# Moving the nine offset-convolution taps of a turn behind the sums of its first and second window pair

**Profiler page.** One profiled execution on the slowest core, in us unless ns is written; L12 is line 12 of the kernel. 1 busy time (PEld: TensorE's weight loads), 2 busy tenths in 40 slices (PEclk: granted clock), 3 DMA queues, 4 the chain that ended last, 5 costly groups with the idle time before them and its releaser, 6 DMA issues.

```text
span 6810.3 us, 154383 instructions
## 1 busy us (share of the span) xinstructions
PE 4694.4 (69%) x62060; PEld 2603.1 (38%) x62061; DVE 4301.5 (63%) x5672; ACT 2602.5 (38%) x4591; POOL 4391.9 (64%) x4258
## 2 busy tenths in 40 slices
PE   2344368887888788878887888788888888882100
PEld 2232234444444444444444444444444444442000
DVE  3545467777777777777777777777777773442221
ACT  1111134444444444444444444444444443441001
POOL 2777777777777777777777777777777760000530
PEclk8555579997999799978997998789989987886555
DMA  3122122212221222122212221212221110004127
GB/s 106 28 56 59 33 58 61 63 37 62 60 60 40 64 59 60 41 65 54 60 45 65 54 60 45 65 48 60 51 52 36 36 33 24 6 7 165 53 64 225
DMA packets 339324, 394.85 MB, mean 58 GB/s; under 512 B 78296, under 2 KB 213848, under 8 KB 337240
## 3 DMA queue, kind: packets, MB, share of 16 engines
q1 hardware_dynamic: 202968, 241.20, 11.8%
q0 software_dynamic: 135680, 143.93, 9.3%
HBM read 231.15 MB, written 152.11 MB: 56 GB/s over the span
## 4 chain that ended last, share of the span: by engine, by line
PE 39%; POOL 17%; DVE 16%; issue 10%; DVEq 6%; DMA 5%; ACT 5%; PEldq 1%; SPq 1%; ACTq 0%; PEld 0%; POOLq 0%
POOL big L561 15%; PE ps L1395 11%; PE ps L1406 7%; PE ps L1415 5%; PE ps L1429 4%; PE ps L1302 3%; PE ps L1333 2%; POOL big L582 2%; DVEq L993 2%; ACT big L711 2%; PE ps L1381 2%; DVE big L1020 2%; ACT big L692 2%; DVE big L992 2%; DVE big L986 1%
## 5 line engine op out<-in xcount | busy, mean ns | idle before, releaser
L561 POOL DMA_INDIRECT big<-kv_table,big x4096 | 4242.1, 1036 | 1354.2 <-issue 1244.0
L1395 PE MATMUL ps<-big,cst 32*64 32x256 f32 x18432 | 968.6, 430 | 294.7 <-ACT big L692 137.0
L1020 DVE TENSOR_TENSOR big<-big,ps 128x512 f32<-128x512 f32 x1152 | 722.9, 683 | 663.8 <-PE ps L1395 660.1
L692 ACT ACTIVATE big<-ps 128x512 f32<-128x512 f32 x1152 | 605.1, 597 | 1083.6 <-PE ps L1395 1079.9
L1395 PEld LDWEIGHTS ps<-big,cst 32*64 32x64 f32 x18432 | 515.3, 146 | 868.0 <-issue 812.6
L1406 PE MATMUL ps<-big,wgt 128*128 128x512 f32 x1152 | 719.2, 715 | 1.6 <-issue 1.6
L644 ACT ACTIVATE big<-big 128x1024 f32<-128x1024 f32 x256 | 270.6, 1057 | 909.0 <-DVE big L986 908.9
L1415 PE MATMUL ps<-big,wgt 128*128 128x512 f32 x1152 | 539.9, 616 | 31.8 <-DVE gm L862 22.3
L956 DVE TENSOR_TENSOR big<-big 128x1024 f32<-128x1024 f32 x256 | 314.0, 1227 | 349.8 <-DMA big<-kv_table,big 329.9
L1429 PE MATMUL ps<-big 64*32 64x144 f32 x16384 | 400.0, 332 | 119.5 <-DVE big L1029 70.1
L1343 PE MATMUL ps<-cst,big 128*128 128x128 f32 x2048 | 327.0, 312 | 217.4 <-ACT big L644 217.2
(11 more groups left out here) (151 smaller groups left out, 6503.8 us busy)
## 6 DMA issues: line engine op xcount, KB each, us to landing
kv_table<-big SPq DMA_DIRECT2D x64, 1024.0 KB, 6.7
big<-kv_table,big POOLq DMA_INDIRECT x4096
big<-x SPq DMA_DIRECT2D x128, 256.0 KB
xn_dram<-big SPq DMA_DIRECT2D x8, 2112.0 KB
y_dram<-big SPq DMA_DIRECT2D x65, 256.0 KB, 2.0
x_dram<-big SPq DMA_DIRECT2D x64, 256.0 KB
big<-y_dram SPq DMA_DIRECT2D x32, 512.0 KB, 4.2
big<-x_dram SPq DMA_DIRECT2D x32, 512.0 KB, 5.5
```

The costliest lines, as they stand in the source:

```text
L561: pool.indirect_dma_start(gat[:, n % GB, s, :], None, kv_entries[m % 2], bass.IndirectOffsetOnAxis(ap=idx[:, j * NS + s:j * NS + s + 1], a ...
L692: act.activation(wide[:, r], ps[:, bank["wide", e * KG + r], :], ACT.Copy).then_inc(wide_ev, 1)
L1020: dve.tensor_tensor(samp.rearrange("p (b m k) s -> p m b k s", b=NB, m=KG)[:, r, b:b + 2, k], wide[:, r].rearrange("p (b s) -> p b s", b=2 ...
L1395: ins = pe.matmul(ps[a * 64:(a + 1) * 64, bank[name, e * KG + r], b * NQ * PP:(b + 1) * NQ * PP] .rearrange("p (q s) -> p q s", s=PP), c(n ...
```

**Timings so far.**

| what | value |
|---|---|
| time, median of 3 runs | 6803.15 us (6801.35 to 6818.03) |
| the profiled execution: time, span | 6812.08 us, 6810.3 us |
| PE busy | 4694.4 us (69%) |
| DVE busy | 4301.5 us (63%) |
| POOL busy | 4391.9 us (64%) |
| ACT busy | 2602.5 us (38%) |
| offset taps in turns (L1406) | 719.2 us, 1152 instructions |
| spreads (L1395) | 968.6 us, 18432 instructions |

**Task.**

```python
x = x + attention(group_norm(x))          # per 8x8 window, 4 heads of 8; k and v gathered at learned places
h = group_norm(x)
off = conv2d(h, w_off, 3x3) + b_off       # 27 channels: the "offset convolution", nine taps
dy, dx, mask = off[0:18:2], off[1:18:2], sigmoid(off[18:27])
val = bilinear_sample(h, places + (dy, dx)) * mask
y = einsum("bckhw,ock->bohw", val, w) + b
x = x + relu(batch_norm(y))
```

**Patch.** The taps leave the places between the spreads. Of a turn that isn't the edge one (q = 1 to 7), taps 0 to 4 now stand at the end of step 1, behind `sums` of the first window pair, and taps 5 to 8 at the end of step 4, behind `sums` of the second. The wait for the projection of the turn before, which protects `ACC`, moves with the first tap. The edge turn keeps its taps in steps 6 and 7. In the turns of m = 8 there are no `sums`, and the taps stand at the end of the same two steps.

```diff
--- before.py
+++ after.py
@@ -1449,7 +1449,7 @@
                     pe.matmul(ps[:, ACC, :], w("wp"), img[mm % 2][:, bass.ds(k * CH, CH)], start=True, stop=True)\
                       .then_inc(proj_mm, 1)
 
-                taps = {1: 0, 2: 2, 3: 4, 4: 6, 5: 8}
+                taps = {1: range(0, 5), 4: range(5, K2)}
 
                 for k in range(12):
                     t = k // 3
@@ -1479,17 +1479,10 @@
                             pe.wait_ge(hx_ready, n + 1)
                             pe.sem_inc(pe_turn, 1)
                         spread(k, 0)
-                        if k == 1 and not edge and attn and (mid or q >= 2):
-                            pe.wait_ge(proj_ready, m * NU + (q - 1))
-                            pe.sem_inc(pe_turn, 1)
-                        if not edge and k in taps:
-                            offset_tap(taps[k])
                         if k == 0:
                             pe.wait_ge(hy_ready, (n + 1) * NB)
                             pe.sem_inc(pe_turn, 1)
                         spread(k, 1)
-                        if not edge and k in taps and k < 5:
-                            offset_tap(taps[k] + 1)
                     if unit and k == 6:
                         pe.wait_ge(samp_ready, (n + 1) * (NE * KG))
                         pe.wait_ge(pat_ev, (n + 1) * 4)
@@ -1544,6 +1537,12 @@
                         dots(j + 1)
                     if attn and k % 3 == 1:
                         sums(j)
+                    if unit and not edge and k in taps:
+                        if k == 1 and attn and q >= 2:
+                            pe.wait_ge(proj_ready, m * NU + (q - 1))
+                            pe.sem_inc(pe_turn, 1)
+                        for i in taps[k]:
+                            offset_tap(i)
 
             combine(0)
             pe.wait_ge(gm_ready, 1)
```

**Outcome.** The kernel now needs 6.3% more time.

The changed kernel takes 7242.64 us (median of 4 runs, 7217.8 to 7245.69) against 6802.97 us: 440 us more by the medians, and a ratio of 1.0633, 95% interval 1.0605 to 1.0661. The span of the profiled execution is 7238.5 us, 428 us above the 6810.3 us of before.

A forecast was written before the change was run, and what follows sets the result against it. The prediction took the compute chain through TensorE and VectorE as the bound. Block costs of 235 us over seven images, partly absorbed by 31 us of gather wait, gave about +200 us: 7000 us, range 6860 to 7120.

The forecast's parts named there:

- Compute is the bound, gathers are not: In turns with both halves, TensorE and VectorE work sets the time; VectorE's gather waits were 31.1 us from 840 to 1700 us.
- A block behind the sums delays the next spreads, and VectorE has nothing else then: After steps 1 and 4: the block delays the following step's wide and tall spreads while VectorE has no other work.
- The size of the blocks: 4.56 and 3.65 us: Estimated block lengths: five taps behind step 1 take 4.56 us, four behind step 4 take 3.65 us.
- Turns 2, 3, 4, 5 and 7 lose 5.9 us each, turns 1 and 6 four together: 33.5 an image, 235 in all: Net block cost per turn, 3.4 us in step 1 plus 2.5 in step 4; VectorE's position work hides step 1's in turns 1, 6.
- 31 us of gather wait absorb part: VectorE's existing waits for gathers, 31 us, were to take up part of the 235 us loss.
- An emptied place leaves a wait of the same length: Between wide and tall spreads: without its 1.25 us tap, TensorE waits equally long for ScalarE's copy, 1.27 us in step 0.
- The part after the last image's attention changes little: The turns of m = 8, where ring and TensorE are less tied, were to change little.
- The other side: VectorE's scores hide both blocks, earlier dots and sums gain 1 us a turn: near 6760 us; faster by over 0.3%: 0.06.

**Why the prediction was right in direction and too small.**

The forecast was +200 us (7000, 6860 to 7120); the kernel became slower by about 440 us (7242.64 against 6802.97). Nearly all of it, 429 us in the profiles, lies in the turns of images 1 to 7, where attention and convolution run together; a turn is an eighth of an image's work. The main cause is the two blocks of taps that TensorE now does between the sums and the next wide spread, one of the matmuls whose results VectorE multiplies next. With zero taps put into the places that the change had emptied, so that the clock stayed up, these turns were still 270 us longer than before. The rest, 429 - 270 = 159 us, came with the clock: with the places empty, the clock granted in the turns was 0.84 of full speed, with them refilled 0.90, and before the change 0.89.

- *Compute is the bound, gathers are not.* This held. VectorE's waits for gathers hardly moved (329.9 to 323.7 us), and GpSimd, which issues them, now waits 432.1 us for free buffers instead of 4.0.
- *A block behind the sums delays the next spreads, and VectorE has nothing else then.* Right. In one turn VectorE waited 5.54 us for the spread behind the first block, where it had waited 0.61 us before the change. With eight of the nine taps left out, and so no blocks, its waits for spreads fell from 1111.9 to 691.4 us (660.1 before the change).
- *The size of the blocks: 4.56 and 3.65 us.* Too small. They were taken from the other convolution's taps; the offset taps took 5.02 and 4.13 us, 0.9 us more a turn. By the medians of the changed kernel, matmuls of the left and right taps, which read from an odd column of the padded rows, followed each other within a block at 0.49 us, those of the middle taps at 0.45, and those of the other convolution, which read one contiguous stretch, at 0.43.
- *Turns 2, 3, 4, 5 and 7 lose 5.9 us each, turns 1 and 6 four together: 33.5 an image, 235 in all.* With the clock held up by the zero taps, turns 2 to 5 lost 7.2 us each, turn 7 lost 7.1, turn 6 lost 3.4 and the edge turn (q = 0) with turn 1 lost 0.3; over images 1 to 6 that is 39.7 us an image, and 270 us for the whole stretch. The mechanism was right here, and the longer taps make up most of the difference: the same sum with their lengths, 5.02 + 4.13 less 1.1 for each of two earlier starts, is 6.95 us a turn.
- *31 us of gather wait absorb part.* Little of it: from 840 to 1700 us, where they were read, 31.1 became 23.1 us.
- *An emptied place leaves a wait of the same length.* This step failed. The place is the one between the two spreads of a step, where a tap used to run. The wait was as long as said (1.25 us for 1.27), but a wait is not a tap: TensorE's clock fell, in one turn to 0.50 for 16.5 us, and there a spread took 2.00 us instead of 1.11. The forecast had no term for the clock. Refilling the places gave back 159 us with the blocks in place. With eight of the nine taps left out and no blocks, the turns were 78 us longer than before at a clock of 0.81, although TensorE had less to do. The blocks alone would have put the kernel near 6803 + 270 = 7073 us (an estimate), inside the range; the clock took it out. The Trainium skill, in TensorE: Matmul & The Clock Gate, section "What's actually happening", says that half rate is the default and that activity releases it. This agrees with the mean clock of 0.84 with the places empty and of 0.90 with zero taps in them.
- *The part after the last image's attention changes little.* Right: 1169.2 us before and 1169.0 us after the change.

The other side, a gain because dots and sums start earlier, is small: 1.1 us was estimated for each emptied place behind the tall spread of step 1 or 4. That fits the kernel with half of the change: with the first block alone and the other four taps back as single ones between the spreads, turns 2 to 5 lost 2.6 us where the block is 5.0 us long, and 5.0 less 2 x 1.1 is 2.8 us. The gain was not measured by itself. It does not pay for the blocks.

**What to carry to other kernels.**

On an engine that works in order, collecting small work into one block costs up to the block's length wherever the next instruction feeds the chain (here 7.2 us a turn for 9.15 us of blocks), and the waits it used to fill remain; size the block by rows of the same instruction. Work that filled TensorE's waits had a second use here: it kept the granted clock up, at 0.90 against 0.84. Before emptying such places, compare the granted clock of stretches with and without them, and price the matmuls of the chain at both levels.

**What the runs showed of the hardware.**

The clock fell without a long pause of TensorE. Ahead of the half-clock stretch at 2926 us, the longest idle time of TensorE in the 16 us from 2910 to 2926 us was 1.25 us, and a block of ten matmuls stood in that stretch without a gap. Two turns in a row with the same instructions on TensorE ran at mean clocks of 0.83 and 0.93, and took 97.0 and 91.9 us.

Zero weights held the clock up as well: with seven taps of a zero matrix added to each turn but the edge ones the mean clock of the turns was 0.90, against 0.84 without them, and at full clock a tall spread still started 2.36 us after its wide one, with the zero tap between them as without it.
